# The causal mask of attention added by TensorE in PSUM, and the exponential read from PSUM

### Which function is being tuned?

```python
q = (x @ Wq).reshape(B, S, 2, h, dh)
k = (x @ Wk).reshape(B, S, 2, h, dh)
v = (x @ Wv).reshape(B, S, 2, h, dh)
...
s1 = jnp.einsum('bshd,bthd->bhst', q1, k1) * scale
s2 = jnp.einsum('bshd,bthd->bhst', q2, k2) * scale
s1 = jnp.where(causal, s1, neg_inf)
s2 = jnp.where(causal, s2, neg_inf)
a1 = jax.nn.softmax(s1, axis=-1)
a2 = jax.nn.softmax(s2, axis=-1)
o = jnp.einsum('bhst,bthd->bshd', a1, v1) - lam * jnp.einsum('bhst,bthd->bshd', a2, v2)
```

### Which lines change?

Ahead of the change the mask is added by VectorE in the pass that writes `prb`. In the changed kernel each score block is left open in PSUM, and four bf16 matmuls (identity by mask, split into two halves of 64 rows, for each of the two heads) add the mask to its last 128 columns. VectorE then only reduces the block from PSUM to the row's negated maximum and writes no scores; ScalarE reads the block from PSUM and writes the exponential to `prb`. The pair of banks is now released by the exponential (`at_exp`) and no longer by VectorE's pass (`at_max`). The wait for the transposes that still read `prb` moves from VectorE to ScalarE, the sign of the scale of q turns, and the mask's constants are cast to bf16 once in the setup.

```diff
-    causal = np.where(q[None, :] > q[:, None], -CAUSAL_FILL, 0.0)
+    causal = np.where(q[None, :] > q[:, None], CAUSAL_FILL, 0.0)
+    halves = lambda m: np.stack([np.concatenate([m[i * DH:(i + 1) * DH]] * 2) for i in range(2)], axis=1)
...
-        "c_mask": np.concatenate([np.zeros((P, S - P)), causal], axis=1).astype(f),
+        "c_mask": np.concatenate([halves(np.eye(P)), halves(causal)], axis=1).astype(f),
...
-        mask = sb("mask", [P, S])
+        masks = sb("masks", [P, 4, P], BF16)
...
+            dve.did(V.tensor_copy(masks[:, :, :], maskf[:, :, :]))
...
@@ attention_tensor, scores(j, s)
                 if step >= 2:
-                    T.wait_ge(at_max, exps(step - 1))
+                    T.wait_ge(at_exp, exps(step - 1))
                 for qc in STEPS[s]:
                     for i in range(2):
                         r = slice(DH * i, DH * i + DH)
-                        last = T.matmul(s_of(j, s, i, qc), q[r, qc * P:(qc + 1) * P], k[r, 0:(qc + 1) * P], start=True, stop=True)
-                        if qc == STEPS[s][-1]:
-                            last.then_inc(at_s, 1)
+                        T.matmul(s_of(j, s, i, qc), q[r, qc * P:(qc + 1) * P], k[r, 0:(qc + 1) * P], start=True, stop=False)
+                    for half in range(2):
+                        for i in range(2):
+                            r = slice(DH * i, DH * i + DH)
+                            last = T.matmul(s_of(j, s, i, qc)[:, qc * P:(qc + 1) * P], masks[r, half, :], masks[r, 2 + half, :], start=False, stop=(half == 1))
+                            if half == 1 and qc == STEPS[s][-1]:
+                                last.then_inc(at_s, 1)
...
@@ attention_scalar
-                A.activation(qT[j % 2], BM[:, :], ACT.Copy, scale=-DH ** -0.5).then_inc(at_qk, 1)
+                A.activation(qT[j % 2], BM[:, :], ACT.Copy, scale=DH ** -0.5).then_inc(at_qk, 1)
...
                 if s == 0 and j >= 2:
+                    A.wait_ge(at_tr, 5 * (j - 1))
                     A.wait_ge(at_rn, 3 * (j - 1))
...
-                        v = prb[j % 2][:, i, p_at[qc]:p_at[qc] + (qc + 1) * P]
-                        A.activation(v, v, ACT.Exp, scale=-1.0, bias=negmax[j % 2][:, place[qc], i:i + 1], accum_out=rowsum[j % 2][:, place[qc], i:i + 1]).then_inc(at_exp, 1)
+                        A.activation(prb[j % 2][:, i, p_at[qc]:p_at[qc] + (qc + 1) * P], s_of(j, s, i, qc), ACT.Exp,
+                                     bias=negmax[j % 2][:, place[qc], i:i + 1], accum_out=rowsum[j % 2][:, place[qc], i:i + 1]).then_inc(at_exp, 1)
...
@@ attention_vector, scores(j, s)
                 if s == 0 and j >= 2:
                     V.wait_ge(at_exp, 8 * (j - 1))
-                    V.wait_ge(at_tr, 5 * (j - 1))
...
-                        V.tensor_tensor_reduce(prb[j % 2][:, i, p_at[qc]:p_at[qc] + (qc + 1) * P], s_of(j, s, i, qc), mask[:, (NT - 1 - qc) * P:S], 1.0, LARGEST,
-                                               ALU.add, ALU.min, negmax[j % 2][:, place[qc], i:i + 1]).then_inc(at_max, 1)
+                        V.tensor_reduce(negmax[j % 2][:, place[qc], i:i + 1], s_of(j, s, i, qc), AX.X, ALU.max, negate=True).then_inc(at_max, 1)
```

More of the change, by code:

```diff
@@ L37 @@
 CAUSAL_FILL = -1e30
-LARGEST = 3.0e38
 def host_constants():
@@ L198, in build @@
         lam_in = at.take("lam_in", [P, 4, DH])
+        maskf = at.take("maskf", [P, 4, P])
         silB = at.take("silB", [P, 2, B, P])
@@ L366, in sync_program @@
             SP.dma_start(lam_in, a["lam"].rearrange("(o q) c -> o q c", o=1).broadcast_to([P, 4, DH])).then_inc(setup_in, 16)
-            SP.dma_start(mask[:, :], a["c_mask"]).then_inc(setup_in, 16)
+            SP.dma_start(maskf, a["c_mask"]).then_inc(setup_in, 16)
             SP.dma_start(x[:, :, :, :], a["x"].rearrange("b (t p) d -> p b t d", p=P)).then_inc(layer0_in, 16)
```

### Where does the old version spend its time?

One profiled execution on the slowest core, in us unless ns is written; L12 is line 12 of the kernel. 1 busy time (PEld: TensorE's weight loads), 2 busy tenths in 40 slices (PEclk: granted clock), 3 DMA queues, 4 the chain that ended last, 5 costly groups with the idle time before them and its releaser, 6 DMA issues.

```text
span 1426.3 us, 21509 instructions
## 1 busy us (share of the span) xinstructions
PE 1214.0 (85%) x7054; PEld 789.5 (55%) x7070; DVE 976.0 (68%) x3408; ACT 642.5 (45%) x1625; POOL 426.0 (30%) x691
## 2 busy tenths in 40 slices
PE   5277677999998579999999999999999996786885
PEld 3266644666555446565556556556556554455555
DVE  2588768999988257767766667666676665275466
ACT  1000025555555146566666666666666663321330
POOL 1013232333323124434433333334343342101010
PEclk9598979999999779999999999999999998787897
DMA  6200020000000000000000000000000000000000
GB/s 190 82 0 1 1 89 1 1 1 1 1 1 1 0 0 1 1 1 1 1 1 1 1 1 1 1 1 1 1 1 1 1 1 1 0 6 5 6 8 8
DMA packets 18398, 15.23 MB, mean 11 GB/s; under 512 B 2416, under 2 KB 16752, under 8 KB 18160
## 3 DMA queue, kind: packets, MB, share of 16 engines
q1 hardware_dynamic: 18288, 13.86, 3.3%
HBM read 12.81 MB, written 1.05 MB: 10 GB/s over the span
## 4 chain that ended last, share of the span: by engine, by line
PE 58%; DVE 23%; ACT 9%; issue 7%; POOL 1%; SPq 1%; DMA 0%; DVEq 0%; POOLq 0%
PE bank L1434 10%; PE bank L1394 9%; PE bank L1400 8%; ACT prb L1459 7%; PE bank L1592 4%; PE bank L1371 4%; PE bank L1348 3%; PE bank L914 3%; PE bank L1723 3%; DVE prob L1189 2%; DVE moe L1784 2%; PE bank L1358 2%; DVE prb L1539 2%; DVE attn L1523 1%; PE bank L752 1%
## 5 line engine op out<-in xcount | busy, mean ns | idle before, releaser
L1484 POOL TENSOR_SCALAR prb<-prb,rnorm 128x512 f32<-128x512 f32 (+3 forms) x512 | 272.8, 552 | 432.9 <-DVE rnorm L1557 432.9
L1459 ACT ACTIVATE prb<-prb,negmax 128x512 f32<-128x512 f32 (+3 forms) x512 | 282.4, 553 | 193.9 <-DVE negmax L1539 188.6
L1539 DVE CUSTOM_DVE_ANT_0 prb<-bank,mask 128x512 f32<-128x512 f32 (+3 forms) x512 | 223.5, 483 | 92.2 <-PE bank L1394 92.1
L1400 PE MATMUL bank<-ident,prb 128*128 128x128 f32 x1280 | 192.0, 281 | 3.9 <-POOL prb L1484 2.6
L1394 PE MATMUL bank<-kT,qT 64*128 64x512 f32 (+3 forms) x1024 | 191.3, 472 | 2.4 <-DVE negmax L1539 2.4
L1400 PEld LDWEIGHTS bank<-ident,prb 128*128 128x128 f32 x1280 | 140.5, 141 | 65.8 <-issue 22.6
L1434 PE MATMUL bank<-prbT,vv 128*64 128x512 f32 (+3 forms) x1024 | 151.9, 439 | 2.3 <-DVE prbT L1550 1.5
L1548 DVE COPY prbT<-bank 128x512 f32<-128x512 f32 x128 | 88.1, 688 | 85.8 <-PE bank L1400 84.8
L1394 PEld LDWEIGHTS bank<-kT,qT 64*128 64x128 f32 x1024 | 83.5, 187 | 63.9 <-issue 32.8
L1434 PEld LDWEIGHTS bank<-prbT,vv 128*64 128x64 f32 x1024 | 63.8, 136 | 85.2 <-issue 84.3
L1466 ACT ACTIVATE prbT<-bank 128x512 f32<-128x512 f32 x128 | 74.8, 585 | 68.8 <-PE bank L1400 68.6
(11 more groups left out here) (436 smaller groups left out, 2080.9 us busy)
## 6 DMA issues: line engine op xcount, KB each, us to landing
ew2T<-in_ew2T SPq DMA_DIRECT2D x1, 1024.0 KB, 6.1
ew<-in_ew SPq DMA_DIRECT2D x1, 1024.0 KB, 5.6
wq<-in_Wq SPq DMA_DIRECT2D x2, 512.0 KB, 4.8
wk<-in_Wk SPq DMA_DIRECT2D x2, 512.0 KB, 6.9
wv<-in_Wv SPq DMA_DIRECT2D x1, 1024.0 KB, 7.8
out<-res SPq DMA_DIRECT2D x16, 64.0 KB, 1.5
wmod<-in_wmod SPq DMA_DIRECT2D x2, 384.0 KB, 3.8
c_filt_sb<-in_c_filt SPq DMA_DIRECT2D x1, 768.0 KB, 6.5
```

The lines of the kernel that those rows point to most:

```text
L1400: last = T.transpose(into[:, at + (qc - kc) * P:at + (qc - kc + 1) * P], prb[j % 2][:, i, p_at[qc] + kc * P:p_at[qc] + (kc + 1) * P], iden ...
L1459: A.activation(v, v, ACT.Exp, scale=-1.0, bias=negmax[j % 2][:, place[qc], i:i + 1], accum_out=rowsum[j % 2][:, place[qc], i:i + 1]).then_ ...
L1484: last = G.tensor_scalar(v, v, rnorm[j % 2][:, place[qc], i:i + 1], 1.0, ALU.mult, ALU.mult)
L1539: V.tensor_tensor_reduce(prb[j % 2][:, i, p_at[qc]:p_at[qc] + (qc + 1) * P], s_of(j, s, i, qc), mask[:, (NT - 1 - qc) * P:S], 1.0, LARGEST ...
```

### How long did it take before?

| | us |
|---|---|
| median of 3 executions | 1426.95 |
| lowest, highest | 1424.07, 1427.7 |
| the profiled execution: its time, its span | 1427.7, 1426.3 |
| PE busy (85% of the span) | 1214.0 |
| DVE busy (68%) | 976.0 |
| ACT busy (45%) | 642.5 |
| POOL busy (30%) | 426.0 |

### What was expected?

The prediction took TensorE to bound the kernel where the change acts. From 1427 us it added 50 for mask matmuls, took off 3 for shorter gaps and added 6 for stalls: 1480 us, range 1455 to 1512 us.

### Did it help?

New time over old: 1.0117, so slower.

The changed kernel takes 1442.6 us (median of 4, 1441.55 to 1443.58) against 1425.78 us before (by now the median of 4): a ratio of 1.0117, interval 1.01 to 1.0135.

A forecast was written before the change was run, and what follows sets the result against it.

The forecast's parts named there:

- Where the time is bound: In the 520 to 1220 us window TensorE bounds, matmuls busy 670.62 of 700 us, so work added there shows nearly in full.
- The price of a mask matmul: On TensorE, 1024 added bf16 matmuls at 75 * 0.65 = 49 ns each, 50 us; without overlap of heads 77 us.
- The relief: VectorE loses accumulator reads (42.3 us) and score writes, exponentials stay about as long; hidden behind TensorE, 3 us credited for shorter gaps.
- Stalls by the later release of the banks: Banks held until the exponential, about 1 us of slack before step (3) of a unit; 6 us charged for occasional stalls.
- The strongest way to the other side: Score-to-transpose latency holds the loop, masks fill TensorE's waits, half the accumulator reads return: 1410 us; chance of faster 0.03.

### Why the change cost 17 us and not 53

The main cause: the mask matmuls lengthen attention, which TensorE bounds, by about 32 us of its time, where 50 were forecast, and half of that is given back, where 3 were forecast: 7 us by waits that they fill, 8.4 us by exponentials that are shorter from PSUM. Without them, the rest of the change kept, the kernel took 1419.5 us; with them 1442.6 us; with each issued twice 1466.9 us.

**Where the time is bound: right.** The prediction said that TensorE bounds attention (342.57 us busy of 350) and that work put on it shows. Issuing each mask matmul twice added 24.3 us to the kernel, so it does. Slower was right, and for the reason given.

**The price of a mask matmul: wrong, and the largest miss.** It was put at 49 ns, 50 us in all, from 75 ns for a full-array bf16 matmul with 128 columns times 0.65 for the overlap of the two heads. Start times show 56 ns for a pair, 28 ns a matmul, 28.7 us in all: the two heads start 7 ns apart and stream side by side. Issuing the masks of one head alone twice, 512 matmuls without a partner, cost as much as issuing those of both heads twice, 1024 matmuls (1466.7 and 1466.9 us).

What misled was busy time divided by count. These matmuls come in short runs, and the last record of a run goes on for 220 to 270 ns after its start, so each quotient holds a share of that tail. From start to start the same rows say something else: the full-array bf16 matmul 62 ns and not 75; the full-array f32 transpose 109 ns and not 150; a pair of f32 score records of 128 columns 109 ns, 55 a record and not 97. The ratio is then 55 / 109, 0.5 and not 0.65, and 62 * 0.5 = 31 ns a mask matmul, close to the 28 measured. Both factors of the price were too high in the same way. The bf16 load, 95 ns by its record, went unseen beside the streams. What should be added instead is 3.5 us: the f32 scores that come behind masks start 55 ns later, once in a unit. The turn from half-array to full-array work, 98 ns, was no new cost; it stood behind the scores and stands behind the masks now.

The Trainium skill, "TensorE: Matmul & The Clock Gate", section "Part 3: Packing small matmuls — row/col tiling", says that matmuls in different row groups run at once, with starts about 4 ns apart. The trace agrees in kind, with 7 ns here. By that rule a pair costs about one stream.

**The relief: wrong, 3 us for 16.** The prediction held that VectorE's and ScalarE's savings stay hidden behind TensorE, and that exponentials stay about as long. But in every second unit TensorE waited for a bank that VectorE's addition to `attn` still read, and that addition comes behind a chain from exponential to reciprocal to VectorE. With the mask matmuls alone added to the kernel before it took 1453.2 us; with the exponential moved to read PSUM, the banks' release moving with it, and nothing else, 1441.7 us; the whole change, with VectorE's lighter pass, 1442.6 us. So the later part of the relief, 8.4 of 9.1 us in attention, is ScalarE's. An exponential with its accumulator read takes, from start to start, 721, 607, 507 and 385 ns for 512 to 128 columns from SBUF, and 678, 563, 465 and 342 ns from PSUM. Six of them stand on the chain that ends with the `attn` addition; in one unit the stretch from the first to the end of the last took 3.73 us before and 3.51 us after (804.57 to 808.30 and 804.04 to 807.55 us). The 0.22 us are close to the 0.26 us by which the stretch from the scores of step (1) to the end of the addition became shorter. The step that failed is thus that the exponentials stay as long and that their time is hidden.

The first part of the relief, 7 us, are waits that the longer TensorE work filled by itself; start times show both places. Ahead of the value projection TensorE came 466 ns late in every second unit before, 353 ns with the masks alone added, and 128 ns in the changed kernel: 3.4 us over 30 units for the masks alone. Ahead of and in the output projection, also once in two units, it lost 143 ns before, 20 ns with the masks alone added and nothing in the changed kernel: 3.7 us. With each mask matmul issued twice both waits are gone. VectorE's accumulator reads, 42.3 us by their row, gave back 0.7 us at most: they ran inside the next instruction's time, and four passes with their reads took 1.39 us before and 1.34 us after (803.75 to 805.14 and 803.25 to 804.59 us).

The Trainium skill, "VectorE: DVE Perf Modes", section "The TRN2 errata", states a fixed part of 224 cycles for a ScalarE operation from SBUF to SBUF and of 172 from PSUM to SBUF. At its 1.2 GHz that is an estimate of 43 ns for each. The traces here agree from start to start, 42 to 44 ns at all four lengths; the records' own lengths differ by only 20 to 32 ns.

**Stalls by the later release of the banks: wrong, 6 us for none.** The slack of 1 us was read rightly (1.1 us after) and it sufficed. In the run in which only the exponential's source and this release changed, the time fell.

**The strongest way to the other side** said that latency held the loop and that the masks would fill waiting time. It was wrong for most of the time and right in kind for a part: 7 of 32 us were filled that way, and the change without its masks is faster than before by 0.4% (1419.5 against 1425.5 us).

In sum, in attention: 28.7 + 3.5 - 7 - 8.4 - 0.7 = 16.1, and 16.0 us were measured. The three reliefs are differences of the same stretch between traces, so that the sum closes is no proof by itself; that the masks fill 7 us is borne out by the start times above.

What stays open: how far the 0.7 us of VectorE's pass are more than noise; what TensorE waited for at the output projection, where the profile names no releaser; and why the part ahead of attention differs by 7 us between the two traces.

### What carries over to other kernels?

Before pricing an added matmul by a row of the profile, read start times rather than busy over count: in short runs the quotient holds the tail of the last record, here 75 ns for a matmul that takes 62. Two matmuls in different halves of the array cost one stream together; by the run in which only one head's masks were doubled, a half-array matmul without a partner costs as much as a pair, so halving a contraction over both row halves pays only if each half has a partner. An engine that is 98% busy can still leave a wait once in two units; find out which chain ends it, because a shorter instruction on that chain is then worth its full length there, while a bigger saving elsewhere is worth next to nothing. Here the part that paid was letting ScalarE read PSUM directly; the part that cost was the mask on TensorE.

### What did the runs show of the hardware?

- Two row halves of the array seem to advance each by itself. With both masks of head 0 issued ahead of those of head 1, the records still show the heads in pairs, 7 ns apart, and the time is unchanged (1440.5 against 1442.6 us). With extra masks for head 1, a score matmul, taken to be head 0's, starts beside masks that the program has ahead of it. The Trainium skill, "TensorE: Matmul & The Clock Gate", section "Part 3: Packing small matmuls — row/col tiling", says that matmuls start and end in program order. The records of these two runs show starts out of it, between row halves; within one half they show none. Whether results can land out of order was not measured.
- An f32 weight load of 64 rows by 128 columns took 187 ns and a bf16 one 95 ns. Behind two pairs of bf16 masks, 56 ns each, the f32 scores came 55 ns later than behind scores.
- Per 128 columns, from start to start, a full-array f32 transpose takes 109 ns, a pair of half-array f32 records 109 ns, and a pair of half-array bf16 matmuls 56 ns.
- ScalarE's exponential with its accumulator read is 42 to 44 ns shorter from PSUM than from SBUF, from start to start, at 128 to 512 columns alike.
- The accumulator read behind a VectorE reduction, 83 ns by its record, starts together with the next instruction (804.24 us for both). From start to start the pass with its read takes 211, 319, 479 and 610 ns for 128 to 512 columns, and the plain reduction that replaced it 198, 310, 470 and 605 ns, so at most 5 to 13 ns are left for the read.
